# Layer 3's input: expert rows weighed and summed by ScalarE and VectorE, then transposed, in place of products with diagonals

### What is the reference?

```python
def _L2_ffn_ref(...):                       # 2 of 8 experts for each token
    ...
    sel = jnp.take_along_axis(eo, topk_i[:, :, None], axis=1)
    y = jnp.sum(sel * topk_w[:, :, None].astype(eo.dtype), axis=1)
    return y.reshape(B, S, D) + identity    # identity: the result of _L2_cond_ref

x = x + _L2_ffn_ref(_L2_cond_ref(x, fside, ...), ...)

def _L3_ffn_ref(input, SU_ug, SU_dp, ...):  # input: r * ratio of layer 3, r = sigmoid(x)
    x = fwht(x * SU_ug) / SCALE
    x_up = x @ W_up.T * (Wscale_ug[:INTER] * SCALE)
    x_gate = x @ W_gate.T * (Wscale_ug[INTER:] * SCALE)
    x = jax.nn.silu(x_gate) * x_up
    x = fwht(x * SU_dp) / SCALE
    x = x @ W_down.T * (Wscale_dp * SCALE)
```

### What was edited?

The two gathered rows of a token have the token on the partition, so its two weights are per-partition scalars. ScalarE now multiplies the first row by its weight (`weigh_first`), VectorE multiplies the second by its weight and adds (`weigh_second`), and TensorE transposes the sum: 16 transposes for each unit instead of 32 products. Even units are summed in place, odd units into the buffer of the raw weights, so that the load of the second chunk's raw weights now waits for the last transposes, and the gathers of unit 3 wait for the sums of unit 1, tile by tile, instead of its products. VectorE no longer builds the diagonals (8 instructions for each unit).

```diff
--- before.py
+++ after.py
@@ -1523,7 +1523,6 @@
         self.ws, self.su = sb("ffn3_ws", [P, 2, NCHUNK, HT]), sb("ffn3_su", [P, NCHUNK, HT])
         self.out_s, self.su_ug = sb("ffn3_out_scale", [P, CT]), sb("in3_su", [P, CT])
         self.minus_H = sb("in3_minus_H", [P, P], F32R)
-        self.diag = [[sb(f"in3_diag{k}_{t}", [P, P]) for t in range(TPB)] for k in range(2)]
         self.in_, self.w_in, self.w2_in = core.event("ffn3_constants", 16), core.event("ffn3_weights_loaded", 16), core.dma_event("ffn3_down_loaded")
 
     def load_scales(self, eng):
@@ -1551,10 +1550,11 @@
         self.banks = banks
         self.ratio_in = [core.event(f"in3_ratio{b}", 16) for b in range(BATCH)]
         self.e = {}
-        self.minus_H, self.su, self.diag = start.minus_H, start.su_ug, start.diag
+        self.minus_H, self.su = start.minus_H, start.su_ug
         own = [start.parts, [core.sb(scope, f"in3_part{t}", [P, CH], F32)[:, :] for t in range(TPB)]]
         lent = [[spare[k][:, t * CH:(t + 1) * CH].bitcast(F32) for t in range(TPB)] for k in range(2)]
         self.parts = [own, lent]
+        self.y = [start.parts, [start.raw[:, t * CH:(t + 1) * CH] for t in range(TPB)]]
         self.gathered = core.queue_event("in3_gathered", 2 * TPB)
 
     def E(self, name):
@@ -1578,28 +1578,33 @@
     def gather(self, eng, i):
         for t in range(TPB):
             if i >= 2:
-                eng.wait_ge(*self.E("cols_of_y").at(CT * (i - 2) + CT - 1))
+                eng.wait_ge(*(self.E("y").at(TPB * (i - 2) + t) if i % 2 else self.E("cols_of_y").at(CT * (i - 2) + CT - 1)))
             for k in range(2):
                 at = bass.IndirectOffsetOnAxis(ap=self.c["moe_source"][k][:, i * TPB + t:i * TPB + t + 1], axis=0)
                 eng.indirect_dma_start(self.parts[i % 2][k][t], None, self.d["expert_out"], at).then_inc(*self.gathered[i % 2 * TPB + t].inc)
 
-    def diagonals(self, eng, i):
-        if i >= 1:
-            eng.wait_ge(*self.E("cols_of_y").at(CT * (i - 1) + CT - 1))
-        for t in range(TPB):
-            for k in range(2):
-                weight = self.c["moe_weight"][:, i * TPB + t, k:k + 1]
-                last = eng.tensor_scalar(self.diag[k][t][:, :], self.c["ident"][:, :], weight, None, ALU.mult)
-        last.then_inc(*self.E("diag").inc)
-
-    def cols_of_y(self, eng, i):
-        eng.wait_ge(*self.E("diag").at(i))
+    def weigh_first(self, eng, i, raw_read):
         for t in range(TPB):
             eng.wait_ge(*self.gathered[i % 2 * TPB + t].at(i // 2 * 2 + 1))
+            if i % 2 and t == 0:
+                eng.wait_ge(*(raw_read.at(0) if i == 1 else self.E("cols_of_y").at(CT * (i - 2) + CT - 1)))
+            eng.activation(self.y[i % 2][t], self.parts[i % 2][0][t], ACT.Identity,
+                           scale=self.c["moe_weight"][:, i * TPB + t, 0:1]).then_inc(*self.E("first").inc)
+
+    def weigh_second(self, eng, i):
+        for t in range(TPB):
+            eng.wait_ge(*self.gathered[i % 2 * TPB + t].at(i // 2 * 2 + 1))
+            eng.wait_ge(*self.E("first").at(i * TPB + t))
+            y, second = self.y[i % 2][t], self.parts[i % 2][1][t]
+            eng.scalar_tensor_tensor(y, second, self.c["moe_weight"][:, i * TPB + t, 1:2], y,
+                                     ALU.mult, ALU.add).then_inc(*self.E("y").inc)
+
+    def cols_of_y(self, eng, i):
+        for t in range(TPB):
+            eng.wait_ge(*self.E("y").at(i * TPB + t))
             for o in range(CT):
-                for k in range(2):
-                    last = eng.matmul(self.banks[:, o, t * P:(t + 1) * P], self.parts[i % 2][k][t][:, o * P:(o + 1) * P],
-                                      self.diag[k][t][:, :], start=k == 0, stop=k == 1)
+                last = eng.transpose(self.banks[:, o, t * P:(t + 1) * P], self.y[i % 2][t][:, o * P:(o + 1) * P],
+                                     self.c["ident"][:, :])
                 if t == TPB - 1:
                     last.then_inc(*self.E("cols_of_y").inc)
 
@@ -2389,6 +2394,8 @@
                     return
                 if i >= BATCH:
                     eng.wait_ge(*w_lo.at(i // BATCH - 1))
+                if i == BATCH:
+                    eng.wait_ge(*inp.E("cols_of_y").at(UNITS - 1))
                 start.load_weights(eng, i)
 
             def send_out(i, slot):
@@ -2443,17 +2450,21 @@
                 eng.activation(hh[t][slot % 2][:, :], hf[t], ACT.Copy).then_inc(*E(f"hh{t}").inc)
 
             high(0, 0)
+            inp.weigh_first(eng, 0, w_lo)
             inp.gate_and_round(eng, 0)
             inp.round_transformed(eng, 0)
+            inp.weigh_first(eng, 1, w_lo)
             silu(0, 0, 0)
             high_h(0, 0, 0)
             inp.gate_and_round(eng, 1)
+            inp.weigh_first(eng, 2, w_lo)
             silu(0, 0, 1)
             high_h(0, 0, 1)
             inp.round_transformed(eng, 1)
             silu(1, 1, 0)
             high_h(1, 1, 0)
             inp.gate_and_round(eng, 2)
+            inp.weigh_first(eng, 3, w_lo)
             silu(1, 1, 1)
             high_h(1, 1, 1)
             inp.round_transformed(eng, 2)
@@ -2608,7 +2619,6 @@
                 eng.wait_ge(*w_hi.at(0))
                 eng.tensor_tensor(wl[0][:, :], raw[:, :], wh[0][:, :].bitcast(F32), ALU.subtract).then_inc(*w_lo.inc)
 
-            inp.diagonals(eng, 0)
             before(eng, "results")
             link = Chain(core, "ffn_scales_chain", 1)
 
@@ -2619,17 +2629,18 @@
             eng.wait_ge(*E("scales").at(0))
             chunk_scale(0, 0)
             first_low()
+            inp.weigh_second(eng, 0)
             inp.gated(eng, 0)
-            inp.diagonals(eng, 1)
             inp.low_transformed(eng, 0)
+            inp.weigh_second(eng, 1)
             hidden(0, 0, 0)
             inp.gated(eng, 1)
-            inp.diagonals(eng, 2)
+            inp.weigh_second(eng, 2)
             hidden(0, 0, 1)
             inp.low_transformed(eng, 1)
             hidden(1, 1, 0)
             inp.gated(eng, 2)
-            inp.diagonals(eng, 3)
+            inp.weigh_second(eng, 3)
             add(0, 0)
             hidden(1, 1, 1)
             inp.low_transformed(eng, 2)
```

### What did one profiled run look like?

One profiled execution on the slowest core, in us unless ns is written; L12 is line 12 of the kernel. 1 busy time (PEld: TensorE's weight loads), 2 busy tenths in 40 slices (PEclk: granted clock), 3 DMA queues, 4 the chain that ended last, 5 costly groups with the idle time before them and its releaser, 6 DMA issues.

```text
span 1691.3 us, 19555 instructions
## 1 busy us (share of the span) xinstructions
PE 1481.3 (88%) x6389; PEld 959.4 (57%) x6422; DVE 1123.0 (66%) x1718; ACT 969.2 (57%) x1270; POOL 468.3 (28%) x434
## 2 busy tenths in 40 slices
PE   5666579999975699996599999699999999999999
PEld 2222234444432456665544444378788888888887
DVE  6899589999996799995777778754422223222223
ACT  5766499999984799995266877543321221221111
POOL 0000133644431222220044545550231321322211
PEclk9999799999997899999699999899999999999999
DMA  7756642221115898875654545570110100101002
GB/s 279 274 203 209 232 155 76 63 82 63 63 44 152 233 232 211 210 165 193 257 160 148 170 154 168 193 254 1 38 38 1 38 25 14 38 0 38 1 13 88
DMA packets 105495, 210.37 MB, mean 124 GB/s; under 512 B 11508, under 2 KB 28404, under 8 KB 101684
## 3 DMA queue, kind: packets, MB, share of 16 engines
q1 hardware_dynamic: 90500, 173.72, 29.9%
q0 software_dynamic: 14896, 35.40, 9.6%
HBM read 140.13 MB, written 52.17 MB: 114 GB/s over the span
## 4 chain that ended last, share of the span: by engine, by line
PE 49%; DMA 2%; DVE 2%; ACT 1%; issue 0%; POOL 0%; SPq 0%; POOLq 0%; DVEq 0%; ACTq 0%
PE ffn_po L2533 10%; PE ffn_pu L2514 10%; PE ffn_pg L2514 10%; PE moe_psum L1920 8%; PE moe_psum L1941 4%; PE ffn_po L1614 2%; PE ffn_po L1601 1%; PE moe_psum L1859 1%; PE moe_psum L1908 1%; DMA rows_of_z<-moe_zrow 1%; PE moe_psum L1931 0%; DMA in_part<-expert_out,moe_source 0%; DVE x L1647 0%; DVE up_front L1655 0%; DMA rt_consts<-in_route 0%
## 5 line engine op out<-in xcount | busy, mean ns | idle before, releaser
L2593 DVE SCALAR_TENSOR_TENSOR up_front<-ffn_pu,ffn_up_scale,up_front 128x512 f32<-128x512 f32 x64 | 48.0, 751 | 289.9 <-PE ffn_pu L2514 289.9
L2436 ACT ACTIVATE up_front<-ffn_pg,ffn_gate_chunk 128x512 f32<-128x512 f32 x64 | 44.1, 689 | 320.7 <-PE ffn_pg L2514 320.7
L2487 POOL TENSOR_TENSOR ffn_hl<-up_front,ffn_hh 128x512 fp32r<-128x512 f32 x64 | 82.9, 1296 | 396.2 <-ACT ffn_hh L2443 396.2
L2603 DVE SCALAR_TENSOR_TENSOR x<-ffn_po,ffn_out_scale,x 128x512 f32<-128x512 f32 x128 | 95.6, 750 | 75.1 <-PE ffn_po L2533 75.1
L2514 PE MATMUL ffn_pg<-zhi,ffn_wh 128*128 128x512 f32 x256 | 101.5, 397 | 0.5
L2533 PE MATMUL ffn_po<-ffn_hh,ffn_wh 128*128 128x512 f32 x256 | 100.6, 393 | 1.3 <-DVE x L1647 1.3
L2514 PE MATMUL ffn_pu<-zhi,ffn_wh 128*128 128x512 f32 x256 | 100.9, 394 | 0.0
L2514 PE MATMUL ffn_pg<-zhi,ffn_wl 128*128 128x512 f32 x256 | 100.4, 392 | 0.0
L2514 PE MATMUL ffn_pu<-zhi,ffn_wl 128*128 128x512 f32 x256 | 100.4, 392 | 0.0
L2533 PE MATMUL ffn_po<-ffn_hh,ffn_wl 128*128 128x512 f32 x256 | 100.1, 391 | 0.0
L2514 PE MATMUL ffn_pg<-zlo,ffn_wh 128*128 128x512 f32 x256 | 99.6, 389 | 0.0
(11 more groups left out here) (354 smaller groups left out, 4053.2 us busy)
## 6 DMA issues: line engine op xcount, KB each, us to landing
wkv_k<-in_fside SPq DMA_DIRECT2D x64, 256.0 KB, 4.3
ratio<-wkv_fn SPq DMA_DIRECT2D x64, 256.0 KB, 3.3
wkv_ek<-exp_k SPq DMA_DIRECT2D x48, 256.0 KB, 3.0
wkv_ekv<-exp_k_times_v SPq DMA_DIRECT2D x48, 256.0 KB, 3.7
expert_out<-moe_eo SPq DMA_DIRECT2D x39, 256.0 KB, 2.2
up_front<-in_gated SPq DMA_DIRECT2D x8, 1024.0 KB, 4.9
x<-in_x SPq DMA_DIRECT2D x4, 1024.0 KB, 7.4
down_first_a<-in_down_raw SPq DMA_DIRECT2D x16, 256.0 KB, 2.6
```

The lines of the kernel that those rows point to most:

```text
L2436: eng.activation(hf[t], p_g[t][:, :], ACT.Silu, scale=scale).then_inc(*E(f"silu{t}").inc)
L2487: eng.tensor_tensor(hl[t][slot % 2][:, :], hf[t], hh[t][slot % 2][:, :].bitcast(F32), ALU.subtract).then_inc(*E(f"hl{t}").inc)
L2593: eng.scalar_tensor_tensor(hf[t], p_u[t][:, :], scale, hf[t], ALU.mult, ALU.mult).then_inc(*E(f"h{t}").inc)
L2603: eng.scalar_tensor_tensor(x[:, o, :], p_o[:, o, :], out_s[:, o:o + 1], x[:, o, :], ALU.mult, ALU.add).then_inc(*E("x").inc)
```

### How fast was the old version?

| | |
|---|---|
| time, median of 3 runs | 1694.31 us (1693.89 to 1697.46) |
| the profiled execution: time / span | 1693.09 us / 1691.3 us |
| TensorE matmuls (PE), busy | 1481.3 us, 88% |
| VectorE (DVE) / ScalarE (ACT) / GpSimd (POOL), busy | 1123.0 / 969.2 / 468.3 us |
| products with diagonals, L1601 | 256 matmul records, 1090.8 to 1184.1 us |
| mean granted TensorE clock | 0.96 |
| `SCALAR_TENSOR_TENSOR` 128x512 on VectorE, L2603, mean | 750 ns |
| `ACTIVATE` 128x512 (Copy) on ScalarE, L2443, mean | 628 ns |
| gather issues on GpSimd, L1584: issue to landing, median | 3.9 us |

### Faster or slower?

The edit hardly moved the run time (-0.29%).

The kernel after takes 1689.92 us (median of 20 runs; 19 of them lie between 1685.01 and 1697.88, and one at 6826.93 is left out of the comparison). The kernel before, run beside it, takes 1694.9 us (20 runs). The ratio is 0.9971, 95% interval 0.996 to 0.9983: 2.9 to 6.8 us less, 4.9 in the middle, against a forecast of 11.8.

What follows compares the result with a forecast made beforehand. From about 1105 us TensorE's instruction stream was taken to bound layer 3's input stage and the gated layer, except unit 0, which waits for gathers. 15.9 - 1.4 - 1.0 - 1.7 = 11.8 us saved: 1682.5 us, between 1678 and 1688.

Steps and rivals of the forecast that it cites:

- A turn of one unit falls from 7.1 to 1.8 us on TensorE, three times.: Units 1, 2 and 3: sixteen transposes replace 64 matmul records, giving back 5.3 us each, 15.9 us together.
- Waits cost their own length.: TensorE's waits in units 1 to 3: counted at 1.0 us and 0.7 us each, with no clock term.
- Unit 1: 1.0 us for the scalings that stand ahead of a silu on ScalarE.: Unit 1: four scalings for unit 2 (2.5 us) use up the slack between silu and rounding; about 1 us lost.
- Units 2 and 3: 0.7 us more each, and 0.3 for the later sums.: Units 2 and 3: TensorE waits longer for VectorE's residual, 0.7 us each, plus 0.3 for later sums; 1.7 us lost.
- Unit 0: 1.4 us, for a scaling and a sum between landing and transposes.: Unit 0, where TensorE waits for gathered rows: scaling and sum delay the last transposes 1.4 us; nothing saved.
- The strongest way to be slower: in-order queues that hold up each of three units by 6 us.: ScalarE and VectorE, 16 more instructions each, delay silu and rounding some 6 us per unit: 1698 us; slower, chance 0.02.
- The later load of the second chunk's weights costs nothing.: Second chunk's weights wait until the last transposes, but some 60 us of products precede their use; nothing counted.

### Why was the forecast right in sign and wrong in size?

The forecast was 11.8 us less, from 15.9 us saved and 4.1 us lost; measured were 4.9 us less (2.9 to 6.8). **The main cause of the small gain: what TensorE no longer computes turned into idle time, and the idle time lowered its clock.** In the profile the transposes save 16.2 us; 8.9 us come back as later starts and waits, and another 5.2 us because matmuls behind the waits run at the lower clock level. That leaves 2.05 us. So the saving was forecast right, and the step that failed is the loss: 4.1 us forecast, 14.1 in the profile. Below, "the stage" is the time from the end of the experts' last product to a silu of the gated layer behind which every kernel takes 462.1 to 462.4 us; it is 151.0 us in the kernel before and 148.95 in the kernel after.

- *A turn of one unit falls from 7.1 to 1.8 us on TensorE, three times.* Right: 7.06 to 1.67 us, 16.2 us in all.
- *Waits cost their own length.* This step failed, and it was never written down: the sum had no term for the clock. The kernel before had the granted clock at 1.00 from 1110 us on. The kernel after waits 2.77, 2.27 and 2.26 us, and soon behind each wait matmuls start 0.43 us apart instead of 0.23 for some 3.5 us, 1.6 us lost each time; 0.4 more in unit 0. Six matmuls whose result is thrown away, put into each wait, left the clock at 1.00 and made the stage 3.1 to 4.4 us shorter, though the first of the three waits ended no sooner; the kernel took 1686.8 us. (The Trainium skill, "TensorE: Matmul & The Clock Gate", section "HAM oscillation — how this bites in real kernels", describes such a circle of waiting and a re-throttled clock for waits on DMA of about 3 to 5 us; the trace shows the same for waits on VectorE, already at 2.25 to 2.77 us.)
- *Unit 1: 1.0 us for the scalings that stand ahead of a silu on ScalarE.* The right place, 3.3 us instead of 1.0, the clock not counted. Measured from the experts' end, unit 1's transform ended 1.9 us earlier than in the kernel before and ScalarE's silu began 2.95 us later: the four scalings took 2.56 us ahead of it, and some 1.4 us came from VectorE, where a product with two operands in SBUF took 2.18 us instead of 0.75 while GpSimd ran a subtraction of 128x512. Both lie on the chain. With GpSimd's subtraction moved ahead of the last gathers the first product came 1.4 us earlier and the wait was 1.92 us; with the scalings behind the rounding of the transformed unit it was 0.32 us, and the kernel took 1683.49 us. (The Trainium skill, "SBUF — State Buffer", section "SBUF: two separate sides", calls the port pair that these two engines share an "**exclusive lock**, not a bandwidth split"; the trace agrees, 2.18 against 0.75 us. The section gives the pair to whichever instruction starts first; here VectorE's record begins 0.32 us ahead of GpSimd's, and yet it is VectorE's that is long.)
- *Units 2 and 3: 0.7 us more each, and 0.3 for the later sums.* It was 1.6 each, the clock not counted. The forecast names the wait for the residual, but not the load of the sigmoid's table (1.28 us), which had been hidden under the long turn too, nor that two of the four residual sums stand behind products that need the sigmoid. With the four sums first both waits were gone, the clock stayed at 1.00 in units 2 and 3 and the kernel took 1683.77 us.
- *Unit 0: 1.4 us, for a scaling and a sum between landing and transposes.* It was 2.4, and 0.4 by the clock. The chain was priced well: with VectorE's subtraction over 128x3072 out of the way in both kernels, the transform started 1.3 us later than before. The rest is a gather that the forecast didn't have. One gather issue was held up for 3.97 us instead of 2.95 by that subtraction, which started earlier relative to the gathers now that the diagonals aren't built ahead of it. With it moved behind unit 0 in the kernel after, unit 0's first product came 2.5 to 2.9 us earlier and the kernel took 1687.66 us. The clock has a part here as well: with ten matmuls whose result is thrown away ahead of unit 0's transform that took 8.08 us instead of 9.75.
- *The strongest way to be slower: in-order queues that hold up each of three units by 6 us.* The queues are the true mechanism of the waits; their price, clock included, was 4.9 us in unit 1 and 3.2 in each of units 2 and 3, each less than the 5.4 us saved there.
- *The later load of the second chunk's weights costs nothing.* Right: everything behind the stage takes 462.1 us in the kernel after and 462.4 in the one before.

With three orders changed (residual sums first, scalings behind the rounding, the large subtraction behind unit 0) and the same arithmetic the kernel took 1675.35 us, ratio 0.9892 (0.9873 to 0.9911). Its stage is 16.8 us shorter than in the kernel before. So the transposes were worth their 16 us, and the place of the new instructions lost most of it.

Open: the stage in two profiles of the kernel after is 2.05 and 3.3 us shorter than in the one before, the times differ by 4.9. The difference between the two profiles is the clock, which fell three times in one and twice in the other. The remaining 1.6 to 2.9 us isn't placed; the lower end of the interval, 2.9 us, would nearly need none, and the end of the experts, which the change doesn't touch, moved by 5.7 us from profile to profile.

### What carries over to other kernels?

When work is taken off the busiest engine, list what the other engines did under its cover (table loads, sums, rounding) and re-time each queue against the new, earlier schedule; every place whose cover is shorter than its chain becomes a wait. On TensorE, price a wait like those here (2.2 to 2.8 us amid dense matmuls) at its length and, most of the time, 1.6 us more for the clock. And put new instructions in an in-order queue behind the ones that the bottleneck waits for: the same instructions in another order were worth 13 us here (ratios to the kernel before of 0.9892 and 0.9971).

### What did the hardware show?

- Of 20 waits of 2.25 to 2.77 us on TensorE behind unit 0's transform, over all profiles, the granted clock fell behind 17; of those under 1 us, behind none, and of the three in between (1.38, 1.92 and 1.98 us) behind none. The same kernel lost the clock behind a wait of 2.26 us in one execution and kept it in another. In unit 0, with its products with diagonals put back, the clock fell behind a wait of 2.20 us for gathered rows and was kept behind one of 2.25 us that followed 3.3 us later.
- A VectorE instruction with two operands in SBUF that starts just before a subtraction of 128x512 on GpSimd took 2.16 to 2.19 us in place of 0.68 to 0.75, whichever instruction happened to be in that place; one that started 0.54 us behind a GpSimd instruction of 1.63 us took 1.63 in place of 0.69.
- While VectorE ran a subtraction over 128x3072 with both operands in SBUF (3.35 us), one indirect gather's issue on GpSimd took 3.97 us instead of 0.95 (3.73 for another gather, with the subtraction moved there); beside VectorE instructions of 0.75 us issues took at most 1.6.
- Sixteen float32 transposes of 128x128 run 0.10 us apart at a granted clock of 1.00, 1.67 us in all; in unit 0, where it is about 0.5, four take 1.12 us.
